# Attention output turned in 32x32 blocks on VectorE instead of being transposed on TensorE

### What is the reference?

```python
# token layers (4 of them): each token attends to keys within 64 places
scores = jnp.where(allowed, scores, -1000000000.0)
probs = jax.nn.softmax(scores, axis=-1)
out = jnp.einsum('bhcqk,bhckd->bhcqd', probs, vb).reshape(B, H, S, d)
a = out.transpose(0, 2, 1, 3).reshape(B, S, Hd)
h = layer_norm(h + a @ Wo[l] + bo[l], ln1_s[l], ln1_b[l])
f = jax.nn.gelu(h @ W1[l] + b1[l], approximate=False)
h = layer_norm(h + f @ W2[l] + b2[l], ln2_s[l], ln2_b[l])
...
# causal layer
att = jax.nn.softmax(jnp.where(causal, att, -jnp.inf), axis=-1)
y = jnp.einsum('bhqk,bhkd->bhqd', att, v).transpose(0, 2, 1, 3).reshape(B, T, C)
y = y @ W_proj + b_proj
```

### What does the change do?

TensorE's two sets of transposes, the three ScalarE copies around them and the token-major divided output are gone. VectorE turns the output straight from PSUM in 32x32 blocks: within each strip of 32 partitions, queries come to lie on partitions and the 16 values and the sum of a head along the free dimension. It adds the padding term to the sums (in the token layers), takes reciprocals, multiplies, and turns the result back in 32x32 blocks. The three heads of a strip are packed into 48 columns of 64, so the rows of the projection's weights are reordered to 128 x 2 (`strip_rows`); a column of ones carries the bias. TensorE waits for the first turn ahead of the up slices. The order of up slices and projection stays. The padding term is kept per block of 32 queries.

```diff
-        def pe_output(ph, pe, K):
-            ...
-        def pe_att_T(ph, pe, K):
-            ph.wait(pe, "att", K.s, K.it)
-            ph.inc(pe_transposes(att[K.s], bank[K.s][3]), "aT_ps", K.s)
-
         def pe_project(ph, pe, K):
             s = K.s
-            ph.wait(pe, "aT", s, K.it)
+            ph.wait(pe, "att", s, K.it)
...
-                    last = nc.tensor.matmul(bank[s][1][:, t * D:(t + 1) * D], hT[s][rows_of(c), c, t * P:(t + 1) * P],
-                                            wo[rows_of(c), c, :], start=(c == 0), stop=(c == 1))
+                    last = nc.tensor.matmul(bank[s][1][:, t * D:(t + 1) * D], attT[s][:, c, t * P:(t + 1) * P],
+                                            wo[:, c, :], start=(c == 0), stop=(c == 1))
...
         def tensor_token(ph, pe, G, V, F, K, B):
...
-            if K:
-                pe_output(ph, pe, K)
             if G:
                 pe_qk(ph, pe, G, F)
-            if K:
-                pe_att_T(ph, pe, K)
+            if B and K:
+                ph.wait(pe, "ot", K.s, K.it)
             if B:
                 pe_up(ph, pe, B, G, F, UP_BEGIN)
...
         def act_probabilities(ph, act, K, B):
...
-            ph.wait(act, "pv", s, K.it, 8)
-            nc.scalar.copy(oT[s][:, 0:2 * S], bank[s][2][:])
-            ph.wait(act, "pv", s, K.it)
-            ph.inc(nc.scalar.copy(oT[s][:, 2 * S:3 * S], bank[s][3][:, 0:S]), "ot", s)
...
-        def act_att(ph, act, K):
-            ph.wait(act, "aT_ps", K.s, K.it)
-            ph.inc(nc.scalar.copy(hT[K.s][0:DC], bank[K.s][3][0:DC, :]), "aT", K.s)
...
+        def dve_turn(ph, dve, ch, K, am):
             s = K.s
+            ph.wait(dve, "pv", s, K.it)
+            ph.inc(nc.vector.transpose(turned[s][:].rearrange("p g q d -> p (g q d)"),
+                                       banks[s][:, 2:4, :].rearrange("p b c -> p (b c)")[:, 0:3 * S]), "ot", s)
+            ph.wait(dve, "ot", s, K.it)
+            sums = turned[s][:, :, :, DH]
+            if am is not None:
+                ch.inc(nc.vector.tensor_tensor(den[s][:], sums, am.unsqueeze(1).to_broadcast([P, 3, QB]), ALU.add))
+                ch.link(lambda: nc.vector.reciprocal(den[s][:], den[s][:]))
+            else:
+                ch.inc(nc.vector.reciprocal(den[s][:], sums))
+
+        def dve_divide(ph, dve, ch, K):
             s = K.s
+            ch.link(lambda: nc.vector.tensor_tensor(
+                packed[s][:, :, 0:3 * DH].rearrange("p q (g d) -> p q g d", g=3), turned[s][:, :, :, 0:DH],
+                den[s][:].unsqueeze(3).to_broadcast([P, 3, QB, DH]), ALU.mult))
             ch.wait()
+            ph.inc(nc.vector.transpose(attT[s][:].rearrange("p c (q r) -> p q c r", r=SQ),
+                                       packed[s][:].rearrange("p q (c r) -> p q c r", r=SQ)), "att", s)
...
+    def strip_rows(w, b):
+        heads = w.reshape(w.shape[0], 3, 4, DH, D)
+        rows = np.zeros((w.shape[0], 4, SQ, 2, D), np.float32)
+        rows[:, :, 0:DH, 0], rows[:, :, DH:, 0], rows[:, :, 0:DH, 1] = heads[:, 0], heads[:, 1], heads[:, 2]
+        rows[:, 0, DH, 1] = b
+        return rows.reshape(w.shape[0], P, 2, D)
```

More of the change, by code:

```diff
@@ L27 @@
 P = 128
+SQ = 32
 D = 192
@@ L34 @@
 T = S // P
+QB = S // SQ
 FF = 768
@@ L61 @@
 MAX_LINKS = 2
-TOK_BACK_LINKS = 6
+TOK_BACK_LINKS = 7
 MASK_LINKS = 1
@@ L111, in constants @@
     far = cols(BAND_COLS, lambda a, b: np.where((np.abs(a // W - b // W) <= 1) & (np.abs(a - b) > W), -NEG_BAND, 0.0))
-    pad = np.zeros((P, T), np.float32)
-    pad[:W, 0] = W
-    pad[-W:, -1] = W
+    q = np.arange(QB) * SQ
+    pad = np.broadcast_to(np.where((q < W) | (q >= S - W), float(W), 0.0)[None], (P, QB))
     inv = (1.0 / 10000.0 ** (np.arange(0, DH, 2, dtype=np.float32) / DH)).astype(np.float32)
@@ L235, in tower @@
         wv = sb("wv", [DC + 1, 2, D], F32)
-        wo = sb("wo", [DC + 1, 2, D], F32)
+        wo = sb("wo", [P, 2, D], F32)
         w1 = sb("w1", [P, 2, FF], F32)
@@ L248, in tower @@
         maskb = sb("maskb", [P, 4, SCOLS], BF16)
-        far = sb("far", [P, SCOLS + T], F32)
+        far = sb("far", [P, SCOLS + QB], F32)
         rope = sb("rope", [P, T, 3, DH], F32)
@@ L252, in tower @@
         live = sb("live", [P, NT + T], F32)
-        amp = sb("amp", [P, NT], F32)
+        amp = sb("amp", [P, B * QB], F32)
         half = sb("half", [P, T], F32)
@@ L257, in tower @@
         hTa = sbs("hTa", [DC + 1, 2, S], F32)
-        hT = sbs("hT", [DC + 1, 2, S], F32)
+        attT = sbs("attT", [P, 2, S], F32)
         nT = sbs("nT", [P, 2, S], F32)
@@ L266, in tower @@
         kT = [x[:, NH:2 * NH, :] for x in qkT]
-        oT = sbs("oT", [P, 3 * S], F32)
+        turned = sbs("turned", [P, 3, QB, SQ], F32)
+        packed = sbs("packed", [P, QB, 2 * SQ], F32)
         mx = sbs("mx", [P, T, NH], F32)
@@ L275, in tower @@
         mseq = sbs("mseq", [P, SCOLS], BF16)
-        den = sbs("den", [P, T, NH], F32)
+        den = sbs("den", [P, 3, QB], F32)
         att = sbs("att", [P, T, D], F32)
@@ L303, in tower @@
         mw = [sb("mw0", [B, PADW], F32), sb("mw1", [B, PADW], F32)]
+        mwq = sb("mwq", [B, QB, P], F32)
         spare = sbs("spare", [P, 2], F32)
@@ L313, in tower @@
                                                          sem("first"))
+        am_four = sem("am_four")
         eye_in, ids_ps, cols_ps, gw_in = sem("eye_in"), sem("ids_ps"), sem("cols_ps"), sem("gw_in")
@@ L316, in tower @@
         by_column = lambda x: x.rearrange("p (b t) -> p t b", t=T)
+        am_quarters = bank[1][2][:, 2 * NT:2 * NT + B * QB].rearrange("p (q b) -> p q b", q=QB)
+        by_block = lambda x: x.rearrange("p (b q) -> p q b", q=QB)
         ids_cols, keep_cols, am_cols = (x.rearrange("p (t b) -> p t b", t=T) for x in (
@@ L323, in tower @@
             h_in=16, r_in=16, hT_ps=1, hT=1, qk_ps=2, v_ps=1, qk=2, v=1, stk=1, xp=32,
-            qh=2, sc1=NH, mx=NH // 2, m=1, mr=16, mT=16, sc2=NH, p=NH, pv=NH, ot=1, otT_ps=2, att=1,
-            aT_ps=1, aT=1, wo_ps=1, var1=1, rstd1=1, h1=1, h1T_ps=1, h1T=1)
+            qh=2, sc1=NH, mx=NH // 2, m=1, mr=16, mT=16, sc2=NH, p=NH, pv=NH, ot=1, att=1, wo_ps=1, var1=1, rstd1=1, h1=1, h1T_ps=1, h1T=1)
         ctx.callback(sem.close)
@@ L762, in scalar_token @@
                 act_top(ph, act, G)
-            if K:
-                act_att(ph, act, K)
             if B:
@@ L956, in dve_maxima @@
             ch.end()
-        def o_tokens(s, t):
-            return bank[s][1 + t][:, 0:SCOLS].rearrange("p (h d) -> p h d", d=32)
-        def dve_sums(ph, dve, ch, K, am):
+        def dve_turn(ph, dve, ch, K, am):
             s = K.s
[L964 to L973, removed]
+            ph.wait(dve, "pv", s, K.it)
[9 more added lines that the diff above has]
+        def dve_divide(ph, dve, ch, K):
             s = K.s
-            if not banded:
-                ph.wait(dve, "y_st", s, K.it, 0)
+            ch.link(lambda: nc.vector.tensor_tensor(
+                packed[s][:, :, 0:3 * DH].rearrange("p q (g d) -> p g q d", g=3), turned[s][:, :, :, 0:DH],
+                den[s][:].unsqueeze(3).to_broadcast([P, 3, QB, DH]), ALU.mult))
             ch.wait()
[L978 to L981, removed]
+            ph.inc(nc.vector.transpose(attT[s][:].rearrange("p c (q r) -> p q c r", r=SQ),
+                                       packed[s][:].rearrange("p q (c r) -> p q c r", r=SQ)), "att", s)
         def input_norm_begin(ph, dve, turn):
@@ L1069, in vector_token @@
                 bc = Chain(ph, dve, K, "bl")
-                dve_sums(ph, dve, bc, K, amp[:, bass.ds(K.pair * (NST * T) + s * T, T)])
-                dve_divide(ph, dve, bc, K, True)
+                dve_turn(ph, dve, bc, K, amp[:, bass.ds(K.pair * (NST * QB) + s * QB, QB)])
+                dve_divide(ph, dve, bc, K)
             if F:
@@ L1147, in vector_causal @@
                 bc = Chain(ph, dve, K, "bl")
-                dve_sums(ph, dve, bc, K, None)
-                dve_divide(ph, dve, bc, K, False)
+                dve_turn(ph, dve, bc, K, None)
+                dve_divide(ph, dve, bc, K)
             if G:
@@ L1358, in first_dve @@
             assert n[0] == FIRST_LINKS, n
+            nc.vector.tensor_copy(mwq[:].rearrange("b q (j r) -> b q j r", r=SQ),
+                                  mw[0][:, 0:S].rearrange("b (q r) -> b q r", r=SQ).unsqueeze(2).to_broadcast([B, QB, P // SQ, SQ])
+                                  ).then_inc(am_four, 1)
             for s in ST:
                 nc.vector.memset(vaug[s][:], 0.0)
+                nc.vector.memset(packed[s][:], 0.0)
                 nc.vector.memset(mrow[s][:], 0.0)
@@ L1365, in first_dve @@
                 nc.vector.memset(vaug[s][:, :, :, DH:DH + 1], 1.0)
+                nc.vector.memset(packed[s][:, :, 3 * DH:3 * DH + 1], 1.0)
                 nc.vector.memset(stack[s][:, :, 0, :, DC:DC + 1], 1.0)
@@ L1371, in first_dve @@
                 nc.vector.memset(hTa[s][DC:DC + 1], 1.0)
-                nc.vector.memset(hT[s][DC:DC + 1], 1.0)
```

(11 more changed lines are left out.)

### What did one profiled run look like?

How to read it: one execution, slowest core, us unless ns; L and a number is a source line. 1 busy time by engine, 2 the same in 40 slices (tenths; PEclk the granted TensorE clock), 3 DMA queues, 4 the chain that set the end, 5 groups by cost and what they waited for, 6 DMA issues and landing times. The chain is left out here.

```text
span 5136.0 us, 119450 instructions
## 1 busy us (share of the span) xinstructions
PE 4854.4 (95%) x41348; PEld 3789.3 (74%) x41348; DVE 3497.0 (68%) x9027; ACT 2869.2 (56%) x6268; POOL 1163.1 (23%) x1094
## 2 busy tenths in 40 slices
PE   5999999999999999999999999789999955999998
PEld 4888888788888788888888888667777743665656
DVE  7888877777777677777777777578888855343432
ACT  2766676667776677666676777546555520111111
POOL 3333321111112112111111111100000001545553
PEclk8999999999999999999999999999999976999999
DMA  6555555444444544445444444244444420323232
GB/s 134 111 110 113 115 111 105 104 100 95 96 95 99 112 95 95 96 100 101 110 100 101 95 96 95 70 100 102 99 99 99 103 68 19 93 67 94 67 92 45
DMA packets 1258685, 488.29 MB, mean 95 GB/s; under 512 B 1062275, under 2 KB 1245216, under 8 KB 1258560
## 3 DMA queue, kind: packets, MB, share of 16 engines
q1 hardware_dynamic: 1230816, 449.78, 39.9%
q0 software_dynamic: 27744, 36.92, 4.3%
HBM read 162.17 MB, written 60.28 MB: 43 GB/s over the span
## 5 line engine op out<-in xcount | busy, mean ns | idle before, releaser
L701 ACT ACTIVATE pT<-banks 128x384 f32<-128x384 f32 x1920 | 861.2, 499 | 272.6 <-PE banks L467 266.9
L941 DVE TENSOR_REDUCE mx<-banks 128x4 f32<-128x768 f32 x768 | 718.9, 949 | 181.9 <-PE banks L434 181.8
L1198 POOL TENSOR_TENSOR rstd<-ve,half 128x2 f32<-128x2 f32 x288 | 216.1, 750 | 2614.3 <-DVE ve L847 2614.3
L387 PE MATMUL banks<-maskb,eyeb 128*128 128x384 bf16 (+1 forms) x2048 | 639.2, 312 | 49.7 <-DVE mx L945 17.0
L434 PE MATMUL banks<-qkT 128*128 128x192 bf16 (+2 forms) x3840 | 635.1, 248 | 0.0
L467 PE MATMUL banks<-qkT 128*128 128x192 bf16 (+2 forms) x3840 | 618.6, 247 | 0.6 <-ACT banks L704 0.5
L564 PE MATMUL banks<-w,pT 128*128 128x192 f32 x3072 | 554.5, 330 | 0.0
L564 PEld LDWEIGHTS banks<-w,pT 128*128 128x128 f32 x3072 | 492.7, 190 | 42.4 <-issue 21.9
L550 PE MATMUL banks<-nT,w 128*128 128x256 f32 x1920 | 473.8, 383 | 6.8 <-DMA b<-in_b 2.6
L772 ACT ACTIVATE pT<-banks,b 128x256 f32<-128x256 f32 x768 | 293.7, 481 | 310.1 <-PE banks L553 310.1
L365 PE MATMUL banks<-wqk,hTa 97*128 97x384 f32 (+1 forms) x1280 | 448.3, 492 | 7.2 <-DMA wqk<-in_wqkv 3.0
(11 more groups left out here) (244 smaller groups left out, 9595.6 us busy)
## 6 DMA issues: line engine op xcount, KB each, us to landing
hcur<-hbuf SPq DMA_DIRECT2D x160, 192.0 KB, 2.5
resid<-hbuf SPq DMA_DIRECT2D x160, 192.0 KB, 2.5
amb<-am_d SPq DMA_DIRECT2D x130, 192.0 KB, 3.0
hbuf<-hout SPq DMA_DIRECT2D x128, 192.0 KB, 2.0
exp_wg<-in_ewg SPq DMA_DIRECT2D x16, 768.0 KB
exp_wu<-in_ewu SPq DMA_DIRECT2D x16, 768.0 KB
exp_wd<-in_ewd SPq DMA_DIRECT2D x16, 576.0 KB
xs<-xr SPq DMA_DIRECT2D x32, 272.0 KB, 2.2
```

The costliest lines, as they stand in the source:

```text
L387: nc.tensor.matmul(part(dst), eyeb[:], part(mask), start=True, stop=ph is not tok)
L701: ph.inc(nc.scalar.activation(pT[s][:, h % NPT, :], keys_bank(ph, s, h)[:, 0:SCOLS], ACT.Exp, scale=SCALE), "p", s)
L941: last = nc.vector.tensor_reduce(mx[s][:, :, at].rearrange("p t h -> p h t"), src[:, :, 0:SCOLS].rearrange("p h (t k) -> p h t k", t=T), A ...
```

### How fast was the old version?

| what | before |
|---|---|
| median of 3 runs | 5139.58 us |
| profiled execution, its own time | 5137.81 us |
| its span | 5136.0 us |
| TensorE busy | 4854.4 us (95%) |
| VectorE busy | 3497.0 us (68%) |
| ScalarE busy | 2869.2 us (56%) |
| 1300 to 2300 us (token layers): TensorE, VectorE, ScalarE busy | 992.39, 721.30, 693.81 us |
| the same stretch: granted TensorE clock | 1.00 |
| 3700 to 4000 us (causal layer): TensorE, VectorE busy | 291.55, 244.28 us |

### Faster or slower?

Run time went down by 2.3%.

The changed kernel takes 5021.76 us (median of 4 runs, 5017.46 to 5027.03) against 5139.03 us: a ratio of 0.9773, 95% interval 0.9756 to 0.9790, 117 us less. Every execution behind the times of this document was in the fast state, but for one of the six of the last experiment, which took 20510 us (its median counts it, its ratio doesn't).

A forecast was written before the change was run, and what follows sets the result against it. TensorE was taken to set the pace in the token layers. Ten transposes gone save 174 us over 160 half-turns, less some 15 us for the transfer queue, giving 4982 us from 5139.03; range 4950 to 5065 us.

The forecast's parts named there:

- TensorE bounds the token layers; the distance between starts is what a transpose is worth: Token layers: TensorE busy 992.4 of 1000 us; six output transposes worth 0.65 us, four of the divided output 0.44 us.
- The 1.09 us counts in all 160 half-turns, 174 us in all: Every half-turn: ten transposes leaving TensorE save 1.09 us each time, 174 us over 160 half-turns.
- The queue of transfers takes back some 15 us: Maxima's transfer ahead of the first score: shorter half-turns leave the queue little slack, so some 15 us of gain is lost.
- VectorE's chain ends before the projection needs it: VectorE's turns, addition, reciprocal and product: near 2.8 us, ending near 2009.6, with the projection wanted near 2011.6.
- ScalarE's three copies are off the path: ScalarE in each half-turn: it loses three copies, which are off the path; no gain was counted for them.
- The strongest way to the other side: VectorE's 32x32 turns at a quarter rate: projection waits over 2 us each half-turn, time near 5300 us; slower given 0.08.

The follow-up runs named there:

- the last experiment: Changed kernel with the first token layer's load of the next hidden rows put behind the maxima's transfers and mask load in the queue; 5014.74 us, ratio 0.9750.

### Why was the prediction right, and where it was not?

The main cause of the 117 us is that ten 128x128 transposes left TensorE, which had no gap to spare in the token layers (busy 992.4 of 1000 us). With ten transposes of the identity put back and nothing else changed, the kernel took 5128.52 us, and 107 of the 117 us were gone.

- **TensorE bounds the token layers; the distance between starts is what a transpose is worth.** Right. The prediction read 0.65 us for the six output transposes and 0.44 us for the four of the divided output, from one start to the next; later token layers went from 25.10 to 24.00 us a half-turn (median distance between VectorE's residual additions, one in each half-turn), and back to 25.09 us with idle transposes at the same places.

- **The 1.09 us counts in all 160 half-turns, 174 us in all.** This step failed. It was read in one half-turn of a token layer and multiplied over a causal layer with another order. There, TensorE transposes the hidden rows after v instead of ahead of it, and q/k has to wait for ScalarE's copy of them. From those transposes to q/k it is 1.27 us in the kernel before and 1.27 us after: the six output transposes had run inside that wait, and their removal only bared 0.67 us of it. Only the other four counted there, 25.26 to 24.81 us. With the hidden rows' transposes and their copy put ahead of v, the causal half-turns took 23.90 us and the kernel 4998.91 us.

- **The queue of transfers takes back some 15 us.** The mechanism was right, and its place was not told. The prediction feared that in a shorter half-turn the transfer of the row maxima would reach TensorE's first score too late. The first token layer also stores embedded rows in that queue, and there the first score waited. With the load of the next hidden rows put behind the maxima's transfer in that layer, its half-turns fell from 24.59 to 24.16 us, 9 us between the first and the twenty-third half-turn. In the steady stretches of the three later token layers the first scores came 4.6 us late in all, in about every second half-turn, 2.2 to 2.3 us after the issue; before the change none did. So the 15 us were of the right order, though no run tried the later layers' part. The Trainium skill, "DMA: Bandwidth & Descriptors", in the section on the anatomy of one DMA, puts most of a fixed cost of about 2.0 us down to the receipt of the write, for another path of issue. This trace has 2.24 us from the issue of the maxima's 12 KB transfer to the score that waited for it, and does not show what the time goes to.

- **VectorE's chain ends before the projection needs it.** Right in the later token layers: two turns (0.97 and 0.71 us on average), addition (0.19), reciprocal (0.30) and product (0.56) come to 2.73 us against the 2.8 us estimated (3.0 us from the first start to the last end), and the second turn ends two microseconds before the projection. TensorE waited for the first turn only where the pipeline drains, 7.4 us in five waits; before the change it waited 8.6 us in six for the divided output there. The second turn itself was mis-sized, 0.56 us estimated from 384 elements, 0.71 us measured for 512: it turns the padding too.

- **ScalarE's three copies are off the path.** Right for steady half-turns: without the copies but with the transposes the later layers took 25.09 us, with both 25.10 us.

- **The strongest way to the other side: 32x32 turns at a quarter of the assumed rate, so that the projection waits over 2 us.** It did not come: the first turn took 0.97 us, close to the 0.95 us of the row maximum of the same size.

The sum, by the starts of the residual additions in the two traces: 121 of the 174 us came. From the first addition of each layer to that of the next, the three later token layers gave 30 us each, where 32 times 1.09 is 35; the first token layer gave 17, the causal layer 16, and some 2 us were lost in filling and ahead of the causal layer. So of the missing 53 us, some 18 are in the first token layer, 18 in the causal layer, and the rest in the three later layers with their borders and in the filling. The last part was not tried; one of its waits in the trace is q/k's for its weights, 2.79 us at the end of the first layer, where it was 1.21 before the change. The measured 5021.76 us is within the range of 4950 to 5065 us, 40 us above the likeliest time of 4982 us. The range was wide enough to hold the causal layer's miss, for which the prediction had no term.

### What carries over to other kernels?

When work leaves the engine that sets the pace, look at what ran beneath that work on other engines: a transfer or a copy that it covered is the next wait, and moving independent work into its place gives the time back. Read the worth of an instruction by the distance between starts, and read it once for each stage with another order. Before a transfer is moved in a queue, look at who waits for it: the store of the embedded rows, for which GpSimd waited, cost 17 us when it was put later, where a later load of hidden rows gave 9 us back in the first layer.

### What did the runs show of the hardware?

Turning 32x32 blocks of 4-byte data on VectorE costs about as much as a row maximum over as many elements: 971 ns for 768 elements a partition from PSUM, where the maximum takes 949, and 711 ns for 512 from SBUF, where the maximum from PSUM takes 679 (means of 160 or more). Between the two turns that is close to 1 ns for each further element, if the two sources cost the same. The Trainium skill, "Vector Engine (DVE) Microarchitecture Reference", section 3.8 on the reshape front-end, says that the transpose is pipelined to sustain one element per cycle per lane; the two durations agree with a steady rate.

A 128x128 transpose of 4-byte data on TensorE is listed with 272 ns, but between its neighbours it held TensorE for only 0.65 / 6 = 0.11 us. The sum of listed durations, 2.7 us for ten, would have promised more than twice what they were worth.

An instruction of VectorE that had nothing to wait for took longer beside GpSimd's work. Centring 128x192 elements from SBUF to SBUF took 0.41 us undisturbed, and 0.6 to 1.9 us in 65 cases in which an instruction of GpSimd ran beside it, in the first layer of the changed kernel and of the one with the later store; each of the 65 ended 0.21 to 0.23 us after GpSimd's instruction did.
